# A first attention written out pair by pair, halves one by one behind it, and another order in the filling before the main loop

**Profiler page.** How to read it: one execution, slowest core, us unless ns; L and a number is a source line. 1 busy time by engine, 2 the same in 40 slices (tenths; PEclk the granted TensorE clock), 3 DMA queues, 4 the chain that set the end, 5 groups by cost and what they waited for, 6 DMA issues and landing times.

```text
span 1988.1 us, 43774 instructions
## 1 busy us (share of the span) xinstructions
PE 1904.1 (96%) x11398; PEld 1488.2 (75%) x11398; DVE 1619.4 (81%) x4827; ACT 1471.2 (74%) x2977; POOL 1323.1 (67%) x1584
## 2 busy tenths in 40 slices
PE   5985799999999999999999999999999999999997
PEld 3973467777777777777777777777777777777776
DVE  3655678888888888888888888888888888888885
ACT  2662377778778777877877787787777778777785
POOL 1220357777777777777777777777777777777774
PEclk9996889999999999999999999999999999999998
DMA  3000010002000200001000200010000200020001
GB/s 106 1 0 26 30 56 20 20 20 62 18 16 19 63 20 20 20 18 59 15 20 20 63 20 16 17 60 20 20 20 20 62 16 15 19 63 20 20 18 27
DMA packets 118088, 57.91 MB, mean 29 GB/s; under 512 B 109696, under 2 KB 116032, under 8 KB 116733
## 3 DMA queue, kind: packets, MB, share of 16 engines
q1 hardware_dynamic: 115250, 56.75, 11.0%
q10 hardware_dynamic: 2795, 0.70, 0.2%
HBM read 24.55 MB, written 0.70 MB: 13 GB/s over the span
## 4 chain that ended last, share of the span: by engine, by line
PE 74%; issue 8%; POOL 7%; DVE 1%; ACT 0%; POOLq 0%; DMA 0%; SPq 0%; DVEq 0%; ACTq 0%
PE ps L968 25%; PE ps L976 14%; PE ps L959 13%; PE ps L980 7%; PE ps L1018 4%; POOL k_W_low L1351 4%; PE ps L1036 3%; PE ps L953 2%; PE ps L1028 2%; PE ps L1003 2%; PE ps L990 1%; PE ps L996 1%; POOL k_aS L1293 1%; PE ps L1019 0%; POOL k_ecs L1337 0%
## 5 line engine op out<-in xcount | busy, mean ns | idle before, releaser
L1517 DVE SCALAR_TENSOR_TENSOR k_W<-ps,k_W 128x688 f32<-128x688 f32 x1028 | 893.3, 869 | 229.8 <-ACT k_W L1161 210.2
L1351 POOL TENSOR_TENSOR k_W_low<-k_W,k_W_high 128x688 fp32r<-128x688 f32 x513 | 850.9, 1659 | 331.6 <-ACT k_W_high L1166 331.6
L1161 ACT ACTIVATE k_W<-ps 128x688 f32<-128x688 f32 x1029 | 766.2, 745 | 363.6 <-PE ps L959 354.0
L968 PE MATMUL ps<-k_W,k_tab 128*128 128x344 f32 x2048 | 677.0, 453 | 0.0
L959 PE MATMUL ps<-k_X,sel 128*128 128x344 f16 x2058 | 471.8, 311 | 9.3 <-DVE k_W L1517 8.8
L968 PEld LDWEIGHTS ps<-k_W,k_tab 128*128 128x128 f32 x2048 | 366.7, 190 | 127.9 <-issue 0.9
L1166 ACT ACTIVATE k_W_high<-k_W 128x688 fp32r<-128x688 f32 x513 | 395.6, 771 | 0.0
L976 PE MATMUL ps<-k_W_high,k_tab_high 128*128 128x344 f32 x1024 | 385.1, 378 | 0.0
L976 PE MATMUL ps<-k_W_high,k_tab_low 128*128 128x344 f32 x1024 | 324.3, 319 | 0.0
L959 PEld LDWEIGHTS ps<-k_X,sel 128*128 128x128 f16 x2058 | 176.7, 99 | 179.0 <-issue 77.6
L980 PE MATMUL ps<-k_W_low,k_tab_high 128*128 128x344 f32 x1024 | 244.7, 320 | 0.1
(11 more groups left out here) (225 smaller groups left out, 2359.8 us busy)
## 6 DMA issues: line engine op xcount, KB each, us to landing
k_tab<-in_tables SPq DMA_DIRECT2D x9, 2048.0 KB, 7.2
k_X<-k_spl SPq DMA_TRANSPOSE x390, 2.3
k_xs<-x2T SPq DMA_DIRECT2D x33, 172.0 KB, 2.1
k_qT<-k_qs SPq DMA_DIRECT2D x33, 86.0 KB, 2.0
cst<-in_consts SPq DMA_DIRECT2D x1, 1024.0 KB, 19.7
wts<-in_weights SPq DMA_DIRECT2D x1, 896.0 KB, 12.9
cst<-in_consts SPq DMA_DIRECT2D x1, 874.5 KB, 17.5
xr<-in_xrows SPq DMA_DIRECT2D x1, 750.0 KB
```

The lines of the kernel that those rows point to most:

```text
L968: mm = mm_(sums, tab[:, slot, at + k, :], W[:, d % RING, k, :], start=(d == 0 and k == 0), stop=(d == NDC - 1 and k == 1))
L1161: A(W[:, d % RING, :, :], ps[:, 2 * (d % 2):2 * (d % 2) + 2, 0:LOUT], ACT.Exp).then_inc(e_done, 1)
L1351: G.tensor_tensor(W_low[:, q % SPLIT_RING, :, :], W[:, d % RING, :, :], W_high[:, q % SPLIT_RING, :, :].bitcast(F32), ALU.subtract).then_i ...
L1517: V.scalar_tensor_tensor(W[:, d % RING, :, :], ps[:, 2 * (d % 2):2 * (d % 2) + 2, 0:LOUT], 0.0, W[:, d % RING, :, :], ALU.is_ge, ALU.mult) ...
```

**Timings so far.**

- median of three runs: 1988.75 us
- the profiled execution: 1989.92 us, span 1988.1 us
- busy: TensorE, VectorE, ScalarE, GpSimd: 96%, 81%, 74%, 67%
- share of the chain that ended last: TensorE 74%, issue 8%, GpSimd 7%
- mean granted TensorE clock: 0.979 of full speed
- first attention, 39.0 to 140.7 us: TensorE idle for the last 3.78 us
- filling, window 231 to 257 us: TensorE busy 15.39 us, granted clock 0.64

**Reference program.**

```python
# token mixer
amp  = abs(rfft(x, axis=1));  src = concat([x[:, -1:], amp]) + pos      # 189 tokens
src  = layer_norm(src + mha(src, 8 heads))                              # the first attention
src  = layer_norm(src + relu(src @ ff_w1.T + b1) @ ff_w2.T + b2)
tau  = clip(softplus(mha(src)[:, -1:]) / 10, 0.01, 1)                   # the second one, last token
h    = sum_k tau**(31 - k) * x[:, t + k] / sum_k tau**k                 # 344 tokens
# retention
n    = layernorm(h);  Q, K = rope(n @ W_Q), rope(n @ W_K)
h    = h + ((Q @ K.T) * decay) @ (n @ W_V)
# product keys, for each of 8 heads and 8 sequences (64 "items")
n    = layernorm(h);  s0, s1 = n @ Wq_pk . pk_keys
w, i = top16 of top16(s0) + top16(s1), softmax
k, v = sum w * keys_table[i], sum w * values_table[i]
h    = h + causal_attention(n @ Wq, k, v) @ Wo
```

**Modification.** The loops of the first attention are written out on every engine, 32 steps one after another. The scores, maxima, exponentials, masks and value copies of the pair behind the last are left out. The keys are read from kT directly instead of from a copy. A pair's second outputs are taken and their sums inverted in the first steps of the next pair, and its last value product comes behind the next pair's first turning. Behind the attention the projection and mean of the first half of the pairs stand ahead of those of the second half, and the feed-forward goes half by half. In the filling, similarities for item 1 and the turning of h come ahead of the second norm of pairs 1 to 3, their copies ahead of pair 3's squares, and the choice of item 1's halves ahead of pair 3's last norm step instead of behind four weights.

```diff
 # GpSimd
-                feed_keys(0, 0)
...
-                with pool.Fori(0, NPAIR // 2) as pp:
-                    for par in range(2):
-                        p = pp * 2 + par
-                        following = (p + 1) % NPAIR
...
+                for p in range(NPAIR):
+                    if p + 1 < NPAIR:
                         pool.wait_ge(oT_ready, 2 * p + 2)
-                        feed_keys(1 - par, following)
                         pool.wait_ge(pv_done, 8 * p + 1)
-                        feed_values(1 - par, following)
-                        for qt in range(2):
-                            divide_by_sums(p, qt)
+                        feed_values(p + 1)
+                    for qt in range(2):
+                        divide_by_sums(p, qt)
 # TensorE, the attention
-                with pe.Fori(0, NPAIR // 2) as pp:
...
+                for k in range(8 * NPAIR):
+                    pe.wait_ge(exp_done, k + 1)
+                    if k % 8 == 6 and k + 2 < 8 * NPAIR:
+                        pe.wait_ge(qz_ready, 2 * (k // 8) + 4)
+                    if k + 2 < 8 * NPAIR:
+                        scores(k + 2)
+                    turn_probabilities(k)
+                    if k >= 1:
+                        if (k - 1) % 8 == 0:
+                            pe.wait_ge(vz_ready, 4 * (k // 8) + 4)
+                        if (k - 1) % 4 == 0:
+                            pe.wait_ge(oz_ready, k // 4 + 1)
+                        values(k - 1)
+                values(8 * NPAIR - 1)
 # TensorE, behind it
-                pe.wait_ge(oT_ready, 2 * NPAIR + 2)
-                pe.wait_ge(exp_done, 8 * NPAIR + 2)
                 for g in range(2):
+                    pe.wait_ge(oT_ready, (NPAIR + 2, 2 * NPAIR + 2)[g])
                     nc.tensor.matmul(ps[:, 4 + g, 0:2 * S], weight("o1"), oT[:, two[g], :], start=True, stop=True).then_inc(proj_mm, 1)
-                layer_norm(0, x1, res_done, 1, 2)
-                for hf in range(2):
-                    for g in range(2):
+                    pe.wait_ge(res_done, g + 1)
+                    nc.tensor.matmul(ps[:, g, 0:2 * S], const("mean"), x1[:, two[g], :], start=True, stop=True).then_inc(mean_mm, 1)
...
+                for g in range(2):
+                    for hf in range(2):
...
-                        pe.wait_ge(relu_done, 8)
+                        pe.wait_ge(relu_done, 4 * g + 4)
 # TensorE, the filling
                 mix(3)
-                for p in range(1, NPAIR):
-                    second_mean(p)
-                    second_variance(p)
-                pe.wait_ge(log_done, 2 * NPAIR)
+                pe.wait_ge(zeroed, 9)
+                pe.wait_ge(ret_done, 3)
+                similarities(1, 1, 0)
+                second_mean(1)
+                pe.wait_ge(ret_done, NPAIR)
                 for t, (t0, m) in enumerate(TT):
                     for p in range(NPAIR):
-                        mm = tr_(ps[0:m, YBANK[t], 128 * p:128 * p + 128], hT[:, p, t0:t0 + m], eye)
+                        mm = tr_(ps[0:m, t, 128 * p:128 * p + 128], hT[:, p, t0:t0 + m], eye)
                     mm.then_inc(y_mm0, 1)
-                pe.wait_ge(zeroed, 9)
-                similarities(1, 1, 0)
+                second_variance(1)
+                second_mean(2)
+                second_variance(2)
+                second_mean(3)
+                second_variance(3)
+                pe.wait_ge(y_ready0, NT)
 # ScalarE, the filling: copy_similarities(1) behind candidate_weights(0), the
 # three copies into y ahead of squares(1, 3) instead of behind deviation(1, 3)
 # VectorE, the filling
                 centred(1, 3)
+                halves(1)
                 normed(1, 3)
-                dve.wait_ge(y_ready0, NT)
                 V.memset(ps[:, 5, :], 0.0).then_inc(bank_zeroed, 1)
                 softmax_sum(0)
                 for d in range(LEAD - 1):
                     weights(0, d)
-                halves(1)
```

More of the change, by code:

```diff
@@ L115, in token_mixer @@
         qz = sb("qz", [128, 2, 2, H, S])
-        kp = sb("kp", [128, 2, S])
         vz = sb("vz", [95, 2, 2, 2, 2, 4 * (64 + DH)])
@@ L160, in token_mixer @@
         plus_done, tau_step, win_step, tsum_step, mix_done = sem("plus_done"), sem("tau_step"), sem("win_step"), sem("tsum_step"), sem("mix_done")
-        zero_done, vz_zeroed, kp_ready, vz_ready, log_done = sem("zero_done"), sem("vz_zeroed"), sem("kp_ready"), sem("vz_ready"), sem("log_done")
+        zero_done, vz_zeroed, vz_ready, log_done = sem("zero_done"), sem("vz_zeroed"), sem("vz_ready"), sem("log_done")
         AHEAD = {pt0_ready: 1, pt1_ready: 1, pv_done: 1, oz_ready: 1, oT_ready: 2}
@@ L203, in _, with feed_values @@
                             nc.gpsimd.memset(head_blocks(95, par, kt, hf)[:, :, :, c0:c0 + DH], 1.0).then_inc(vz_zeroed, 1)
[L205 to L210, removed]
+                def feed_values(p):
                     for kt, (k0, kn) in enumerate(QT):
-                        v = vt[0:kn, kt, 128 * p:128 * p + 128] if isinstance(p, int) else vt[0:kn, kt, bass.ds(p * 128, 128)]
+                        v = vt[0:kn, kt, 128 * p:128 * p + 128]
                         for hf in range(2):
                             c0 = 32 * hf
-                            nc.gpsimd.tensor_copy(head_blocks(kn, par, kt, hf)[:, :, :, c0:c0 + DH],
+                            nc.gpsimd.tensor_copy(head_blocks(kn, p % 2, kt, hf)[:, :, :, c0:c0 + DH],
                                                   v.rearrange("p (b f j d) -> p b f j d", b=2, f=2, j=4)[:, :, hf]).then_inc(vz_ready, 1)
@@ L219, in divide_by_sums @@
                     q0, m = QT[qt]
-                    o = oT[:, bass.ds(p, 1), q0:q0 + m].rearrange("p a s -> p (a s)")
                     pool.wait_ge(rz_ready, 4 * p + (2 * qt + 2))
-                    pool.wait_ge(vz_ready, 4 * p + 8)
+                    pool.wait_ge(vz_ready, 4 * min(p + 2, NPAIR))
                     for g in range(4):
                         hf, at = g % 2, 32 * g
-                        a = nc.gpsimd.tensor_tensor(o[at:at + 32], oz[at:at + 32, qt, hf, 0:m], rz[at:at + 32, qt, 0:m], ALU.mult)
+                        a = nc.gpsimd.tensor_tensor(oT[at:at + 32, p, q0:q0 + m], oz[at:at + 32, qt, hf, 0:m], rz[at:at + 32, qt, 0:m], ALU.mult)
                     a.then_inc(oT_ready, 1)
-                pool.wait_ge(k_ready, 2)
-                feed_keys(0, 0)
                 pool.wait_ge(v_ready, 1)
                 pool.wait_ge(vz_zeroed, 9)
-                feed_values(0, 0)
-                with pool.Fori(0, NPAIR // 2) as pp:
-                    for par in range(2):
-                        p = pp * 2 + par
-                        following = (p + 1) % NPAIR
-                        pool.wait_ge(score_done, 8 * p + 1)
+                feed_values(0)
+                for p in range(NPAIR):
+                    if p + 1 < NPAIR:
                         pool.wait_ge(oT_ready, 2 * p + 2)
-                        feed_keys(1 - par, following)
                         pool.wait_ge(pv_done, 8 * p + 1)
-                        feed_values(1 - par, following)
-                        for qt in range(2):
-                            divide_by_sums(p, qt)
+                        feed_values(p + 1)
+                    for qt in range(2):
+                        divide_by_sums(p, qt)
                 pool.wait_ge(oT_ready, 2 * NPAIR + 2)
@@ L286, in _, with scores @@
                 pe.wait_ge(v_ready, 1)
-                def scores(par, t):
+                def scores(k):
+                    p, t = k // 8, k % 8
                     qt, j = t // 4, t % 4
@@ L294, in scores, with turn_probabilities @@
                             mm = nc.tensor.matmul(ps[0:n, 2 * (t % 2) + b2, hf * S:(hf + 1) * S],
-                                                  qz[:, par, b2, 4 * hf + j, q0:q0 + n], kp[:, par, :], start=True, stop=True)
+                                                  qz[:, p % 2, b2, 4 * hf + j, q0:q0 + n], kT[:, p, :], start=True, stop=True)
                     mm.then_inc(score_done, 1)
-                def turn_probabilities(k, t):
+                def turn_probabilities(k):
+                    t = k % 8
                     n = QT[t // 4][1]
@@ L306, in turn_probabilities, with values @@
                     mm.then_inc(ptr_done, 1)
-                def values(k, par, t):
+                def values(k):
+                    par, t = k // 8 % 2, k % 8
                     qt, j = t // 4, t % 4
@@ L323, in _ @@
                 pe.wait_ge(qz_ready, 2)
-                pe.wait_ge(kp_ready, 1)
-                scores(0, 0)
-                scores(0, 1)
-                with pe.Fori(0, NPAIR // 2) as pp:
[L328 to L346, removed]
@@ L348, in _ @@
-                pe.wait_ge(oT_ready, 2 * NPAIR + 2)
-                pe.wait_ge(exp_done, 8 * NPAIR + 2)
+                pe.wait_ge(k_ready, 2)
+                scores(0)
+                scores(1)
+                for k in range(8 * NPAIR):
```

(69 more changed lines are left out.)

**Predicted.** The prediction took TensorE to bound the first attention and summed 2.0 + 1.9 + 1.1 + 3.5 + 1.0 = 9.5 us, all in front of a loop that only starts earlier. It forecast 1979.2 us, range 1974 to 1985.

**After the run.** New time over old: 0.9958, so close to no change.

The changed kernel takes 1980.08 us (median of seven runs, 1978.03 to 1984.71) against 1988.75 us before. The ratio is 0.9958, with a 95% interval of 0.9946 to 0.9969: 8.4 us less, between 6.2 and 10.7. The profiled execution took 1981.56 us, its span 1979.8 us.

What follows compares the result with a forecast made beforehand.

Steps and rivals of the forecast that it cites:

- The scores of a pair that is not there: End of the first attention: 2.7 us of TensorE work goes, but the last turnings stand open to their copies; 2.0 us counted.
- The forecast's way to slower: Written-out first attention: run-once code supplied more slowly than a loop could cost 25.6 us, some 2005 us; slower given 0.07.
- The first half's projection inside TensorE's wait for the last divided outputs: Behind the first attention: first half's projection and mean run inside TensorE's 3.78 us wait; 1.9 us gained.
- The feed-forward's wait for all eight ReLUs: Feed-forward: the second product's 1.12 us wait goes, as the first half finds its four ReLUs done; 1.1 us.
- Item 1's halves: Item 0's filling: VectorE's choice, ahead of a mask the loop awaits, moves into its 3.23 us deviation wait; 3.5 us.
- Turning h at the front of the chain instead of its end: Filling: 2.82 us of TensorE turning leave the chain's end, but the variances start later; 1.0 us counted as gained.

**Why the forecast of the time held, and where its steps did not.**

The forecast was 9.5 us less, 1979.2 us; measured were 8.4 us less, 1980.08 us. The main cause is that TensorE's work and waits in front of the 64-item loop went, in two places whose gains add up: the new filling alone made the kernel 5.2 us faster (ratio 0.9974, 0.9963 to 0.9985), the new attention, norm and feed-forward alone (the front, from here on) 3.4 us (0.9983, 0.9974 to 0.9992). In the profiled executions the loop's third exact table step came 8.09 us sooner, and the span was 8.3 us shorter. The forecast had put 4.5 us on the filling and 5.0 on the front. Both lie inside the intervals; by the middle values one is too small and the other too large, and that the sum is nearer than its terms is partly luck.

- **The scores of a pair that is not there: 2.0 us counted, 1.99 measured.** The attention took 95.89 us from its first score to its last value, after 97.88; with the new front it lies between 95.4 and 96.0 in five traces, with the old one between 97.8 and 98.1 in three. Leaving 2.7 us of TensorE work out did open the last two turnings to their copies, as the forecast said.
- **Writing the loops out cost nothing that the traces show.** A step takes 2.92 us in both traces (score groups at 124.49 and 127.41 us after the change). The forecast's way to slower, code that is supplied too slowly, is not seen in the attention.
- **The first half's projection inside TensorE's wait for the last divided outputs: 1.9 us counted, at most 0.7 found in the traces and nothing measurable in the time. This step failed.** With both halves projected behind the wait again and all else changed, the kernel took 1980.53 us, after 1980.08. From the projection behind the wait to the feed-forward the changed kernel needed 9.02 us and this one 8.76; over all eight traces, of kernels that differ in more than this, it is 8.61 us on average with the first half projected early and 9.34 without. The forecast moved work off the path and left the price of the rest alone. But TensorE's clock went down as the work was pieced out: in the stretch from 138.3 to 143 us the granted clock was 0.50, and the second half's projection took 1.63 us where the first half's had taken 0.90. In two more traces with the same order that projection still took 0.90 us, and the mean behind it 1.63. The first half's variance, ready early, stood in program order behind the second half's mean.

Busy time by stretch in the changed kernel, with the granted clock in the third column from the right:

```profile
128.00:138.30 10.30, 8.30 (x98) 6.16 (x96) 4.01 (x7) 6.07 (x20) 2.83 (x8) 1.00 0.01 2
138.30:143.00 4.70, 3.98 (x6) 1.68 (x6) 1.16 (x2) 0.25 (x2) 2.37 (x3) 0.50 0.00 0
```

  A clock of 0.50 is 1.2 of 2.4 GHz. Between 134.7 and 138.3 us TensorE had worked for 1.8 us of 3.6. The Trainium skill, "TensorE: Matmul & The Clock Gate", section "HAM oscillation — how this bites in real kernels", says of a loop that waits for a DMA behind each burst of matmuls that the clock falls back in every wait and the next burst starts cold. This trace agrees that a slow product follows a pause, with 0.90 and 1.63 us for the same product; but no pause from 134.7 to 143 us was longer than 1.06 us, less than the waits of that loop.
- **The feed-forward's wait for all eight ReLUs: 1.1 us counted, 1.12 gone.** Its second product follows the first without a gap.
- **What the front lost again: not counted.** The new front was 5.0 us ahead at the second feed-forward product and 3.3 us ahead at the second block, with no change between. In the four traces with the new front and no added products the stage between the second mean and the second block took 35.78 to 37.00 us, in the two without the front 34.46. With TensorE kept busy by products that nobody reads, it took 31.98 us with the old front and 31.99 with the new: the loss there is the clock. By the ratios the front is worth 3.4 us with these products as without them, with intervals that don't exclude 5. At equal mean granted clock, executions with the new front are 4.2 to 5.2 us shorter where the filling is the old one and 2.5 to 4.0 where it is the new one, so a part of the missing 1.6 us is the clock of whole executions. How much of it comes with the front's new timing and how much is chance stays open.
- **Item 1's halves (VectorE's choice of its largest scores, ahead of a weight that the loop waits for): 3.5 us counted, about 2 found.** The term was taken as VectorE's time, 3.54 us from 256.07 to 259.61. TensorE, which sets the time there, was at the first table step for part of it and waited only 1.68 us for the weight behind it. Put back into the changed kernel, the halves bring a wait of 1.28 us back and cost 2.4 us by the ratios, whose intervals overlap. From the first weight logarithm to the third exact table step the traces with the halves moved are 1.9 us shorter on average (14.01 against 15.93). So the term seems too large, though the times alone don't exclude 3.5.
- **Turning h at the front of the chain instead of its end: 1.0 us counted, 2.2 to 2.7 found in the traces. This was too small.** The sum left out that item 1's similarities, 1.49 us at the end of the chain before, move with it; no run parts the two. And the forecast took the later variances for lost time. They start 0.96 us later against the similarities (7.64 instead of 6.68 us), but the last one only 0.39 us later (15.81 instead of 15.42), as TensorE's waits for ScalarE absorb the work. From item 0's similarities to the first weight logarithm 21.46 us became 18.77, and that logarithm now waits 1.45 us for the DMA that brings the transposed scores in. With the halves put back it was 19.28 us, as with the new filling alone, so this gain is not that of the halves.

**What to carry to other kernels.**

Price a removed delay by the wait of the engine that sets the time, not by the duration of the work that went: 3.5 us of VectorE ahead of the loop were a wait of 1.68 us on TensorE and about 2 us of time. In a stage of short dependent pieces, moving one TensorE product into an idle gap need not pay, because products issued one by one with pauses between may run at half the clock, as here from 138.3 to 143 us: read the granted clock of that stage beside the durations. And when two parts of a change are tested alone, cut their traces at shared points; the unchanged stages tell how much of a difference of 1 or 2 us is the clock.

**What was not expected.**

Seventeen float32 products that nobody reads, put into TensorE's waits in front of the loop, made the kernel before 6.8 us faster by the ratio (0.9966, 0.9954 to 0.9979). Of this 2.5 us lie in the stage that holds them, the second attention (31.98 us after 34.46), where the second attention's key product fell from 2.89 to 1.54 us and its value products from 2.60 to 1.96. Right behind them the second block's first means fell from 4.07 to 2.55 us, with the granted clock at 1.00 from 187 to 194 us. The rest is not explained: in the two traces it lies mostly in two stages that the edit does not touch, 1.65 us in the feed-forward ahead of the products, whose first product took 3.15 us instead of 5.41, and 1.67 us between the first weight logarithm and the third exact table step.

Unchanged stages took different times in different traces: the retention lies between 34.49 and 37.04 us in eight of them, and in the two with products added the granted clock from 210 to 218 us was 0.79 and 0.57. The Trainium skill, "TensorE: Matmul & The Clock Gate", section "Part 1: The HAM clock gate", says that the number of slow matmuls at the start of a kernel differs from run to run of one kernel. No two of the eight traces are of one kernel, so no run here shows that of a stage. But the times of one kernel do go with its clock: the changed kernel's seven executions reach from 1978.03 us at a mean granted clock of 0.983 to 1984.71 us at 0.978.
